# Adding the score mask on VectorE, fused with the maximum, instead of by identity matmuls on TensorE

## The chip, the cores and the metric

The kernel runs on the 8 cores of one Trainium2 chip. Its time is device microseconds of the slowest core. Four of the eight cores carry work (cores 2, 6, 0 and 4 own batch rows 0 to 3), the other four end after some 64 us. Core 4 owns the last row and is the slowest: its span is 1892.6 us. Times of the kernel before, in three runs: median 1891.33 us, lowest 1885.28, highest 1896.46.

## The reference, cut to what matters

Four layers follow each other, each `x = x + attention(norm(x)) * silu(ffn(norm(x)))`, for 4 rows of 1024 tokens with 128 channels. The attention of layer 0 is a band: a query sees the 250 keys up to itself. That of layer 1 is causal. Both have 16 heads of 8 channels:

```
# layer 0 (after a rotary turn of q and k)
delta = pos[:, None] - pos[None, :]
mask = (delta >= 0) & (delta < 250)
scores = einsum('bhtd,bhsd->bhts', q, k) * 8 ** -0.5
attn = softmax(where(mask, scores, min), axis=-1)
# layer 1
mask = tril(ones((S, S)))
attn = softmax(where(mask, scores, -1e9) / sqrt(8), axis=-1)
```

Layer 2 has capacity-bounded experts that need the tokens of the rows ahead counted, which is why a core computes layers 0 and 1 of other rows too. Layer 3 is a state-space block and local attention.

## The kernel before, in words

**Rows and batches.** A core computes layers 0 and 1 for up to four rows, one row after the other in one phase per layer; core 4 does four rows (the third one only to its first half). `attention_layer` (L897) lays out both phases. The 16 heads go in four groups of four heads, and the queries of a row in two halves of 512, so a phase has *batches* of (group, half): on core 4 there are 7 halves times 4 groups, 28 batches in each layer, 16 on a first half and 12 on a second.

**Two passes over the scores.** The first pass finds the largest score of each query, so that the exponential of the second can be taken with it subtracted. For each tile of 128 queries TensorE multiplies q by the keys into one of four PSUM banks named `mx` (a *fill*, L1262), with the keys in runs of up to 512. A bank holds four heads where the run is 128 keys wide, two where it is 256, and one where it is 384 or 512. VectorE takes the maximum of a whole bank with one `tensor_reduce` into `mhalf` (L1324). In a band batch on a first half there is one fill 128 wide, two 256 wide and eight 384 wide; on a second half sixteen 384 wide. In a causal batch there are, for either half, 1, 2, 4 and 4 masked fills of width 128, 256, 384 and 512, and on a second half 16 unmasked ones of width 512 beside them.

**The masks of the first pass.** Keys that a query must not see are lowered by 1e30 before the maximum: a matmul of the identity with a bf16 mask is accumulated on the bank, behind each head's own matmul (L1265). `max_masks` (L977) lists the pieces: one of 128 columns in a causal fill that reaches the diagonal; in a band fill of 384 columns one of 134 and one of 128, in one of 256 columns one of 6 and one of 128, and in one of 128 columns one of 128.

**The chain of the maxima.** When all fills of a batch are reduced, VectorE combines them into `mrow` (L1330), TensorE transposes that (L1274), VectorE makes three bf16 parts of its negative (`neg`, L1336 to L1343), and SyncE moves them by DMA beside q in `qs`. The second pass of the batch waits for these DMAs. It computes the scores transposed into `ps_st` (L1199, its mask at L1228 is not touched here), ScalarE takes the exponential (L1291), and TensorE multiplies by the values into `ps_o` (L1185).

**The order.** Each engine's program is written out by `weave`, which merges generators by a planned time. The plan takes the cost of a block of scores (`block_cost`), of a fill (`fill_cost`, L990) and of a reduction (`reduce_cost`, L994), and sets the length of each batch from them. The fills of the next batch are put between the scores of this one. The four `mx` banks go around a ring that fills share with the transposes, the projections of the next row (`L703`, `L712`) and the other branch of the layer (in layer 1 the experts, L1931 and L1958, accumulated by VectorE at L1900); `open_bank` makes TensorE wait until the bank's last reader is done, and each engine executes its program in order.

Of the kernel before, what the change touches and what calls it, by code (L numbers as in the profile page):

```python
# [17 lines left out]
BF16 = mybir.dt.bfloat16  # L18
U32 = mybir.dt.uint32
I32 = mybir.dt.int32  # L20
ALU = mybir.AluOpType
ACT = mybir.ActivationFunctionType
AX = mybir.AxisListType

B, T, C = 4, 1024, 128
P = 128
NT = T // P
HALF = 512
# [6 lines left out]
EDGE = 2 * P - CONTEXT  # L35
# [116 lines left out]
def constants():  # L152

    q, k = np.arange(P)[:, None], np.arange(P)[None, :]
    later = np.where(k > q, -BIG, 0.0)
    far1 = np.where(P + q - k >= CONTEXT, -BIG, 0.0)
    far2 = np.where(2 * P + q - k >= CONTEXT, -BIG, 0.0)
    masks = [("later_qk", later), ("later_kq", later.T), ("band_qk", np.concatenate([far2, far1, later], 1)),
# [17 lines left out]
MASKS = "later_qk"  # L176
# [15 lines left out]
class Net:  # L192
# [31 lines left out]
    n = 0  # L224
# [687 lines left out]
def attention_layer(net, mode, scale, proj, ffns, arrivals=(), departures=(), halves=None):  # L912
# [7 lines left out]
    nc = net.nc  # L920
    rows = len(ffns)
    form = net.form
    R = form.rows
    paired = form.groups == 2
# [17 lines left out]
    for e, (g, hf) in enumerate(batches):  # L942
        opens.append(len(blocks))
        for kt in range(NT):
            lo, hi = queries_of(kt)
# [11 lines left out]
    for e, (g, hf) in enumerate(batches):  # L957
        row = []
        for t in range(4 * hf, 4 * hf + 4):
            lo, hi = keys_of(t)  # L960
            for i, k0 in enumerate(range(lo, hi, HALF)):
                k1 = min(hi, k0 + HALF)
# [14 lines left out]
    def max_masks(t, k0, k1):  # L977
        lo, hi = keys_of(t)
        if mode == "causal" and k1 == hi:
            return [(net.later_qk, 0, P, hi - P - k0, hi - k0)]  # L980
        if mode == "band":
            at = 3 * P - (hi - lo)
            return [(net.band_qk, max(a, at), z, max(a, at) - at, z - at) for a, z in ((0, P + EDGE), (2 * P, 3 * P)) if z > at]
        return []
# [5 lines left out]
    def fill_cost(f):  # L990
        t, k0, k1, h, n, i = f
        return n * ((k1 - k0) / 2400 / form.groups + 0.06 * len(max_masks(t, k0, k1)))

    def reduce_cost(f):  # L994
        return (f[4] * (f[2] - f[1]) + (150 if paired else 62)) / 960
# [108 lines left out]
    with net.phase("att", names + proj.names + several) as (S, blk):  # L1104
# [135 lines left out]
        def maxima(pe):  # L1240
            for i, (at, kind, e, n) in enumerate(side):
# [3 lines left out]
                if kind == "fill":  # L1245
# [13 lines left out]
                    masks = max_masks(t, k0, k1)  # L1259
                    for j in range(heads):  # L1260
                        row, lane = form.lane(h0 + j)
                        last = nc.tensor.matmul(bank[:, j * w:(j + 1) * w], qs[g % net.stacks][row:row + R, hf, lane, (t - 4 * hf) * P:(t - 4 * hf + 1) * P],  # L1262
                                                ks[g % net.stacks][row:row + R, lane, k0:k1], start=True, stop=not masks)
                        for k, (m, a, z, c0, c1) in enumerate(masks):
                            last = nc.tensor.matmul(bank[:, j * w + c0:j * w + c1], net.ident_bf, m[:, a:z], start=False,  # L1265
                                                    stop=(k == len(masks) - 1))
# [37 lines left out]
        def reductions(dve):  # L1304
# [4 lines left out]
            for i, (at, kind, e, n) in enumerate(side):  # L1309
# [9 lines left out]
                elif kind == "fill":  # L1319
                    t, k0, k1, h0, heads, part = fills[e][n]  # L1320
                    dve.wait_ge(S["mx_full"], i + 1)
                    if n == 0 and e >= 2:
                        dve.wait_ge(S["combined"], e - 1)
                    nc.vector.tensor_reduce(mhalf[:, e % 2, h0:h0 + heads, t - 4 * hf, part],  # L1324
                                            bank[:, 0:heads * (k1 - k0)].rearrange("p (n w) -> p n w", n=heads),
                                            AX.X, ALU.max).then_inc(S["mx_used"], 1)
# [2260 lines left out]
def build(nc, x, prior, flags, valid, out, packs, streams, consts, const_where, local):  # L3587
    ctx = ExitStack()
    with ctx:
# [24 lines left out]
        bf = {n: net.sbuf(n + "_bf", [P, const_where[n][1]], BF16) for n in ("ident", "later_qk", "later_kq", "local_qk", "local_qk0")}  # L3614
# [12 lines left out]
        with ExitStack() as early:  # L3627
            for i in range(2):
                resident[i] = early.enter_context(nc.sbuf_tensor(f"w{i}", [P, packs[i][0].shape[1]], F32))
            for n in ("band_qk", "band_kq"):  # L3630
                bf[n] = early.enter_context(nc.sbuf_tensor(n + "_bf", [P, const_where[n][1]], BF16))
            places[:0] = [(resident[i], packs[i][1]) for i in range(3)]
            net.ident_bf, net.later_qk, net.later_kq, net.band_qk, net.band_kq, net.local_qk, net.local_qk0 = (
                bf[n][:, :] for n in ("ident", "later_qk", "later_kq", "band_qk", "band_kq", "local_qk", "local_qk0"))
# [291 lines left out]
```

## Time and profile before

| core 4 | us |
|---|---|
| profiled execution, span (the page gives no other time of it) | 1892.6 |
| median of three runs | 1891.33 |
| PE busy over the span | 1561.7 (83%) |
| DVE busy | 1081.2 (57%) |
| ACT busy | 894.2 (47%) |
| layer 0 attention phase with its fills | 68 to 560 |
| layer 1 attention phase with its fills | 618 to 1476 |
| the rest behind them | 1476 to 1892.6 |

The page's chain of waits covers only the last instructions (an update at the very end), so the two phases are read by windows and by groups of instructions. PE is TensorE's matmuls, PEld its weight loads, DVE VectorE, ACT ScalarE, POOL GpSimd. The duration of a matmul includes its way through the array; how long one holds the engine is read from the distance between two starts.

### The profile page before, as it was taken

How to read it: one execution, taken by the hardware profiler on the slowest of the kernel's cores; microseconds unless marked ns; L12 is line 12 of the kernel's file. 1: busy time of each engine (PE TensorE's matmuls, PEld its weight loads, DVE VectorE, ACT ScalarE, POOL GpSimd, SP SyncE). 2: the span in 40 equal slices, each digit the busy share in tenths (PEclk: the TensorE clock that was granted, in tenths of full speed). 3: DMA queues.
4: the chain of work that ended last, by engine and by line, in shares of the span. 5: the costliest groups of instructions: out<-in, count | busy, mean ns of one | idle time of the engine just before them, and what ended most of it. 6: DMA issues, size and time to landing. Idle time of an engine off the chain costs nothing. (4 is left out here: it accounts for less than half of the span.)

```text
span 1892.6 us, 33488 instructions; the slowest of 8 cores (62.7 to 1892.6 us)
## 1 busy us (share of the span) xinstructions
PE 1561.7 (83%) x12525; PEld 960.4 (51%) x12525; DVE 1081.2 (57%) x2620; ACT 894.2 (47%) x2036; POOL 236.2 (12%) x250
## 2 busy tenths in 40 slices
PE   1788998877996788888888989889989736898986
PEld 0555656545663444444454545554544424566564
DVE  1776775565663745656645547455554353686564
ACT  0355554533554255445545554435445523346364
POOL 0311020030002102000110002001000000460410
PEclk9799999877998799989889989987999957999999
DMA  5312212223310201211002111220110200141130
GB/s 146 95 28 72 52 27 72 52 48 84 87 28 20 77 1 26 71 26 27 13 15 71 26 27 26 71 50 2 27 26 1 90 2 10 46 104 32 43 91 15
DMA packets 62381, 86.35 MB, mean 46 GB/s; under 512 B 13664, under 2 KB 39392, under 8 KB 60896
## 3 DMA queue, kind: packets, MB, share of 16 engines
q1 hardware_dynamic: 60160, 81.40, 16.5%
q10 hardware_dynamic: 2016, 2.36, 0.5%
q8 instruction: 110, 1.80, 0.4%
q14 instruction: 95, 0.78, 0.1%
HBM read 52.89 MB, written 17.30 MB: 37 GB/s over the span
## 5 line engine op out<-in xcount | busy, mean ns | idle before, releaser
L1291 ACT ACTIVATE prob<-ps_st 128x384 f32<-128x384 f32 (+3 forms) x1184 | 474.9, 446 | 644.8 <-PE ps_st L1228 581.7
L1324 DVE TENSOR_REDUCE mhalf<-mx 128x1 f32<-128x384 f32 (+3 forms) x868 | 505.9, 619 | 360.6 <-PE mx L1265 299.0
L1262 PE MATMUL mx<-ks,qs 72*128 72x384 bf16 (+3 forms) x1088 | 336.7, 350 | 97.6 <-DVE g_tok L1900 44.7
L1199 PE MATMUL ps_st<-qs,ks 75*128 75x384 bf16 (+3 forms) x1184 | 343.2, 321 | 23.1 <-ACT prob L1291 12.3
L1185 PE MATMUL ps_o<-prob,vst 128*32 128x128 f32 (+3 forms) x2784 | 238.2, 430 | 0.0
L1262 PEld LDWEIGHTS mx<-ks,qs 72*128 72x128 bf16 x1088 | 112.5, 105 | 206.6 <-issue 63.9
L1199 PEld LDWEIGHTS ps_st<-qs,ks 75*128 75x128 bf16 x1184 | 118.7, 102 | 124.1 <-ACT prob L1291 71.5
L1958 PE MATMUL mx<-stream 128*128 128x128 f32 x1024 | 155.8, 297 | 3.3 <-DVE g_tok L1900 3.2
L1958 PEld LDWEIGHTS mx<-stream 128*128 128x128 f32 x1024 | 139.2, 206 | 35.5 <-issue 27.5
L1228 PE MATMUL ps_st<-band_kq_bf,ident_bf 128*128 128x128 bf16 (+1 forms) x880 | 129.9, 221 | 0.0
L1931 PE MATMUL mx<-xn_ch,stream 128*128 128x512 f32 x256 | 119.5, 614 | 2.6 <-ACT stream L1917 2.6
L1265 PE MATMUL mx<-band_qk_bf,ident_bf 128*128 128x134 bf16 (+2 forms) x832 | 121.4, 228 | 0.0
L1373 POOL COPY vst<-v_tok 128x256 f32<-128x256 f32 x32 | 13.5, 425 | 748.9 <-PE ps_o L1185 747.7
L1228 PEld LDWEIGHTS ps_st<-band_kq_bf,ident_bf 128*128 128x128 bf16 x880 | 89.5, 102 | 26.3 <-issue 9.7
L1265 PEld LDWEIGHTS mx<-band_qk_bf,ident_bf 128*128 128x128 bf16 x832 | 87.1, 106 | 29.2 <-issue 8.6
L1228 PE MATMUL ps_st<-later_kq_bf,ident_bf 128*128 128x128 bf16 x448 | 96.5, 230 | 0.0
L1265 PE MATMUL mx<-later_qk_bf,ident_bf 128*128 128x128 bf16 x448 | 96.0, 238 | 0.0
L1185 PEld LDWEIGHTS ps_o<-prob,vst 128*32 128x32 f32 x2784 | 61.4, 111 | 61.9 <-issue 28.1
L1900 DVE SCALAR_TENSOR_TENSOR g_tok<-mx,ffn_small,g_tok 128x128 f32<-128x128 f32 x256 | 73.7, 342 | 31.1 <-PE mx L1958 30.1
L1917 ACT ACTIVATE stream<-mx,w 128x512 f32<-128x512 f32 x128 | 81.6, 690 | 9.7 <-PE mx L1931 7.2
L1931 PEld LDWEIGHTS mx<-xn_ch,stream 128*128 128x128 f32 x256 | 48.1, 196 | 59.3 <-issue 37.9
L3230 ACT ACTIVATE v_tok<-ps,nm,lrq 128x128 f32<-128x128 f32 x128 | 56.5, 452 | 6.6 <-DVE nm L3347 6.6
(405 smaller groups left out, 2155.0 us busy)
## 6 DMA issues: line engine op xcount, KB each, us to landing
qs<-q_scr SPq DMA_DIRECT2D x186, 96.0 KB
ks<-k_scr SPq DMA_DIRECT2D x90, 192.0 KB
lkt<-o SPq DMA_DIRECT2D x64, 64.0 KB, 2.0
k_scr<-stream SPq DMA_DIRECT2D x15, 256.0 KB, 3.2
k_scr<-part SPq DMA_DIRECT2D x15, 256.0 KB, 4.3
stream<-stream SPq DMA_DIRECT2D x3, 1025.0 KB, 7.0
lve<-lv SPq DMA_DIRECT2D x6, 512.0 KB, 5.1
qs<-neg SPq DMA_DIRECT2D x168, 4.0 KB, 1.8
```

The costliest lines, as they stand in the source:

```text
L1185: last = nc.tensor.matmul(ps_o[32 * h:32 * h + 32, a - hf * HALF:z - hf * HALF], vst[:, g % 2, kt, h, :], prob[:, b % PROBS, h, a - q0:z - ...
L1199: return nc.tensor.matmul(score_bank(GH * b + n)[:, 0:q1 - q0], ks[g % net.stacks][row:row + R + 3, lane, kt * P:(kt + 1) * P], qs[g % net ...
L1228: last = nc.tensor.matmul(ps_st[:, (GH * b + n) % 3, c0:c1], net.ident_bf, m[:, a:z], start=False, stop=(j == len(masks) - 1))
L1262: last = nc.tensor.matmul(bank[:, j * w:(j + 1) * w], qs[g % net.stacks][row:row + R, hf, lane, (t - 4 * hf) * P:(t - 4 * hf + 1) * P], ks ...
L1265: last = nc.tensor.matmul(bank[:, j * w + c0:j * w + c1], net.ident_bf, m[:, a:z], start=False, stop=(k == len(masks) - 1))
L1291: nc.scalar.activation(prob[:, b % PROBS, h, 0:q1 - q0], ps_st[:, u % 3, 0:q1 - q0], ACT.Exp, scale=scale).then_inc(S["exped"], 1)
L1324: nc.vector.tensor_reduce(mhalf[:, e % 2, h0:h0 + heads, t - 4 * hf, part], bank[:, 0:heads * (k1 - k0)].rearrange("p (n w) -> p n w", n=h ...
L1900: nc.vector.scalar_tensor_tensor(out=self.out_tok[:, t, :], in0=self.bank_of("outp", self.row, u)[:, j * C:(j + 1) * C], scalar=gate[:, t, ...
L1917: nc.scalar.activation(self.h[:, i, j, :], self.bank_of("hid", self.row, 2 * self.EACH * k + n), ACT.Gelu, bias=self.net.W(f"l1_b1_{e}", s ...
L1931: nc.tensor.matmul(bank, W(f"l1_w1_{e}")[:, j * P:(j + 1) * P], self.src_ch[:, c * HALF:(c + 1) * HALF], start=True, stop=True).then_inc(S ...
L1958: last = nc.tensor.matmul(bank[:, t * C:(t + 1) * C], self.h[:, i, j, t * P:(t + 1) * P], W(f"l1_w2_{e}", self.HB, j), start=(j == 0), sto ...
L3230: nc.scalar.activation(pr[:, g, i, :], ps[:, t % 2, g, i, :], ACT.Exp, bias=nm[:, u % 4, i:i + 1], scale=norm[t][:, i // 2, g, i % 2:i % 2 ...
```

## The change

The mask matmuls of the first pass go. The reduction of a masked fill becomes one `tensor_tensor_reduce` for each head: it reads the head's part of the bank and a bf16 mask of the same width, adds them, writes the sum back over the bank, and writes the largest of the sums to `mhalf`. An unmasked fill keeps its `tensor_reduce`. For the causal layer a table of 512 columns, 384 zeros and then the triangle, takes the place of the triangle of 128. The planner's costs follow: a fill has no mask term, and a masked reduction costs 80 cycles on top of the columns of each head, where it cost 62 a bank.

```diff
-    masks = [("later_qk", later), ("later_kq", later.T), ("band_qk", np.concatenate([far2, far1, later], 1)),
+    masks = [("causal_qk", np.concatenate([0.0 * far1, 0.0 * far1, 0.0 * far1, later], 1)), ("later_kq", later.T), ("band_qk", np.concatenate([far2, far1, later], 1)),
...
-    def max_masks(t, k0, k1):
+    def max_mask(t, k0, k1):
         lo, hi = keys_of(t)
         if mode == "causal" and k1 == hi:
-            return [(net.later_qk, 0, P, hi - P - k0, hi - k0)]
+            return net.causal_qk[:, HALF - (k1 - k0):HALF]
         if mode == "band":
-            at = 3 * P - (hi - lo)
-            return [(net.band_qk, max(a, at), z, max(a, at) - at, z - at) for a, z in ((0, P + EDGE), (2 * P, 3 * P)) if z > at]
-        return []
+            return net.band_qk[:, 3 * P - (hi - lo):3 * P]
+        return None
...
-        return n * ((k1 - k0) / 2400 / form.groups + 0.06 * len(max_masks(t, k0, k1)))
+        return n * (k1 - k0) / 2400 / form.groups
...
-        return (f[4] * (f[2] - f[1]) + (150 if paired else 62)) / 960
+        return (n * (k1 - k0) + (150 if paired else 62 if max_mask(t, k0, k1) is None else 80 * n)) / 960
...
-                    masks = max_masks(t, k0, k1)
                     for j in range(heads):
                         row, lane = form.lane(h0 + j)
                         last = nc.tensor.matmul(bank[:, j * w:(j + 1) * w], qs[g % net.stacks][row:row + R, hf, lane, (t - 4 * hf) * P:(t - 4 * hf + 1) * P],
-                                                ks[g % net.stacks][row:row + R, lane, k0:k1], start=True, stop=not masks)
-                        for k, (m, a, z, c0, c1) in enumerate(masks):
-                            last = nc.tensor.matmul(bank[:, j * w + c0:j * w + c1], net.ident_bf, m[:, a:z], start=False,
-                                                    stop=(k == len(masks) - 1))
+                                                ks[g % net.stacks][row:row + R, lane, k0:k1], start=True, stop=True)
...
-                    nc.vector.tensor_reduce(mhalf[:, e % 2, h0:h0 + heads, t - 4 * hf, part],
-                                            bank[:, 0:heads * (k1 - k0)].rearrange("p (n w) -> p n w", n=heads),
-                                            AX.X, ALU.max).then_inc(S["mx_used"], 1)
+                    mask, w = max_mask(t, k0, k1), k1 - k0
+                    if mask is None:
+                        last = nc.vector.tensor_reduce(mhalf[:, e % 2, h0:h0 + heads, t - 4 * hf, part],
+                                                       bank[:, 0:heads * w].rearrange("p (n w) -> p n w", n=heads), AX.X, ALU.max)
+                    else:
+                        for j in range(heads):
+                            own = bank[:, j * w:(j + 1) * w]
+                            last = nc.vector.tensor_tensor_reduce(own, own, mask, 1.0, -3e38, ALU.add, ALU.max,
+                                                                  mhalf[:, e % 2, h0 + j, t - 4 * hf, part:part + 1])
+                    last.then_inc(S["mx_used"], 1)
```

The order on TensorE, at the first fills of layer 0 in the program of the core with four rows (`mx` is the bank of maxima, L1662 a matmul of the other branch). Before:

```order
L1262 MATMUL mx<-ks_26,qs_26 128x256
L1265 MATMUL mx<-band_qk_bf,ident_bf 128x6
L1265 MATMUL mx<-band_qk_bf,ident_bf 128x128
L1262 MATMUL mx<-ks_26,qs_26 128x256
L1265 MATMUL mx<-band_qk_bf,ident_bf 128x6
L1265 MATMUL mx<-band_qk_bf,ident_bf 128x128
```

And in the changed program, from the same bank on:

```order
L1261 MATMUL mx<-ks_26,qs_26 128x128 x4
L1665 MATMUL mx<-w,stream 128x128 x4
L1261 MATMUL mx<-ks_26,qs_26 128x256 x4
L1261 MATMUL mx<-ks_26,qs_26 128x384 x2
L1674 MATMUL mx<-w,stream 128x128 x4
```

The fills stand at the same places between the other branch's matmuls, without the masks. Further on, single fills move by a few scores.

The order on VectorE, in layer 0 of the same program, at the second batch's fills (sixteen banks of 384, each one instruction). Before:

```order
L1330 TENSOR_REDUCE mrow<-mhalf 128x16
L1336 TENSOR_SCALAR neg<-mx 16x128
L1338 SCALAR_TENSOR_TENSOR nrest<-mx,neg 16x128
L1341 CAST neg<-nrest 16x128
L1343 TENSOR_TENSOR neg<-nrest,neg 16x128
L1324 TENSOR_REDUCE mhalf<-mx 128x1 x16
L1330 TENSOR_REDUCE mrow<-mhalf 128x16
```

And in the changed program, at the end of the first batch, ahead of the same chain of the maxima:

```order
L1327 ISA mx,mhalf<-mx,band_qk_bf 128x384
L1327 ISA mhalf 128x1
L1637 TENSOR_TENSOR g_tok_25<-mx,stream 128x512
L1327 ISA mx,mhalf<-mx,band_qk_bf 128x384
L1327 ISA mhalf 128x1
L1333 TENSOR_REDUCE mrow<-mhalf 128x16
L1339 TENSOR_SCALAR neg<-mx 16x128
```

Each `tensor_tensor_reduce` is two instructions in the program: one that reads bank and mask and writes the bank, and one with no input that writes the single column of `mhalf`.

## Rows read from the trace of the kernel before

**Rows 1.** all cores: us from first to last instruction, mean granted TensorE clock.

```profile
core 0: 1851.4 us, clock 0.911
...
core 4: 1892.6 us, clock 0.900
```

**Rows 2.** attention stages, windows: us, busy (count) PE PEld DVE ACT POOL; clock, DMA share, GB/s.

```profile
68.00:560.00 492.00, 427.40 (x4448) 285.88 (x4446) 315.12 (x710) 240.21 (x598) 60.90 (x58) 0.89 0.23 59
618.00:1476.00 858.00, 754.55 (x4967) 423.91 (x4965) 484.14 (x1195) 425.06 (x827) 52.55 (x55) 0.91 0.13 32
```

**Rows 3.** instruction groups by shape: count, busy us, mean ns, idle before.

```profile
L1324 DVE TENSOR_REDUCE mhalf<-mx 128x1 f32<-128x384 f32 x432 | 226.0, 552 | 130.1 <-PE mx L1265 127.5
L1324 DVE TENSOR_REDUCE mhalf<-mx 128x1 f32<-128x512 f32 x304 | 197.2, 684 | 123.9 <-PE mx L1265 66.3 <-PE mx L1262 56.8
...
L1265 PE MATMUL mx<-band_qk_bf,ident_bf 128*128 128x128 bf16 x448 | 98.0, 231 | 0.0
...
L1265 PE MATMUL mx<-later_qk_bf,ident_bf 128*128 128x128 bf16 x448 | 96.0, 238 | 0.0
...
L1265 PE MATMUL mx<-band_qk_bf,ident_bf 128*128 128x134 bf16 x320 | 75.0, 234 | 0.0
...
L1324 DVE TENSOR_REDUCE mhalf<-mx 128x2 f32<-128x512 f32 x88 | 59.2, 686 | 37.8 <-PE mx L1265 37.6
...
L1324 DVE TENSOR_REDUCE mhalf<-mx 128x4 f32<-128x512 f32 x44 | 30.4, 690 | 68.8 <-PE mx L1265 67.5 <-DVE neg L1343 1.3
...
L3230 ACT ACTIVATION_READ_ACCUMULATOR v_tok<-ps,nm,lrq 128x1 f32 x128 | 25.6, 200 | 0.0
```

**Rows 4.** timeline of PE in layer 0: start us, us, line, tiles, count, idle before.

```profile
209.51 0.28 PE L1265 MATMUL mx<-band_qk_bf,ident_bf 128*128 128x134 bf16 x2
209.62 0.33 PE L1199 MATMUL ps_st<-qs,ks 75*128 75x384 bf16 x1
```

**Rows 5.** timeline of PE in layer 1.

```profile
908.34 0.22 PE L1265 MATMUL mx<-later_qk_bf,ident_bf 128*128 128x128 bf16 x1
908.39 0.38 PE L1199 MATMUL ps_st<-qs,ks 75*128 75x512 bf16 x1
```

**Rows 6.** timeline of DVE in layer 0.

```profile
250.75 0.55 DVE L1324 TENSOR_REDUCE mhalf<-mx 128x1 f32<-128x384 f32 x1
251.21 0.68 DVE L719 COPY xn_ch<-mx 128x512 f32<-128x512 f32 x1
```

**Rows 7.** timeline of DVE in layer 1.

```profile
905.32 0.16 DVE L1769 FIND_INDEX8 ffn_small<-top,ffn_small 128x8 uint32<-128x8 f32 x1
905.40 0.67 DVE L1324 TENSOR_REDUCE mhalf<-mx 128x4 f32<-128x512 f32 x1
905.99 0.08 DVE L1769 MATCH_VALUE_LOAD ffn_small<-top,ffn_small 128x8 f32 x1
```

**Rows 8.** layer 0 in windows of 20 us: first, fullest and last with DVE above 14.

```profile
70.00:90.00 20.00, 16.59 (x108) 11.66 (x106) 14.73 (x32) 3.90 (x7) 1.80 (x1) 0.68 0.54 154
...
130.00:150.00 20.00, 18.62 (x200) 11.29 (x202) 18.23 (x33) 10.84 (x30) 9.17 (x8) 1.00 0.01 3
...
470.00:490.00 20.00, 18.39 (x221) 13.39 (x216) 14.61 (x32) 9.35 (x26) 2.94 (x3) 1.00 0.43 114
```

**Rows 9.** waits in layer 0: engine, line, awaited, us in total, times, longest.

```profile
PEld mx L1262 <- DVE mhalf L1324: 10.7, 28, 3.0
```

**Rows 10.** waits in layer 1.

```profile
PEld mx L1262 <- DVE g_tok L1900: 57.0, 37, 2.5
...
PEld mx L1262 <- DVE mhalf L1324: 34.0, 75, 1.4
```

**Rows 11.** timeline of PE behind the first maxima of layer 0.

```profile
77.18 0.37 PE L1274 MATMUL mx<-table,mrow 128*16 128x128 f32 x1 [1.78 <-DVE mrow L1330]
77.34 0.53 PE L1262 MATMUL mx<-ks,qs 72*128 72x384 bf16 x1
```

**Rows 12.** timeline of DVE in the load stage.

```profile
18.38 0.22 DVE L278 CAST later_qk_bf<-masks 128x128 bf16<-128x128 f32 x1
```

More of the change, by code:

```diff
@@ L173, in constants @@
     return [(n, np.asarray(a, np.float64).astype(np.float32)) for n, a in parts + masks]
-MASKS = "later_qk"
+MASKS = "causal_qk"
 def local_tables():
@@ L991, in fill_cost @@
         t, k0, k1, h, n, i = f
-        return n * ((k1 - k0) / 2400 / form.groups + 0.06 * len(max_masks(t, k0, k1)))
+        return n * (k1 - k0) / 2400 / form.groups
     def reduce_cost(f):
-        return (f[4] * (f[2] - f[1]) + (150 if paired else 62)) / 960
+        t, k0, k1, h, n, i = f
+        return (n * (k1 - k0) + (150 if paired else 62 if max_mask(t, k0, k1) is None else 80 * n)) / 960
     max_time = [sum(map(reduce_cost, r)) + 1.4 for r in fills] + [0.0]
@@ L3613, in build @@
         net.ident, net.rope_cos, net.rope_sin = K("ident"), K("rope_cos"), K("rope_sin")
-        bf = {n: net.sbuf(n + "_bf", [P, const_where[n][1]], BF16) for n in ("ident", "later_qk", "later_kq", "local_qk", "local_qk0")}
+        bf = {n: net.sbuf(n + "_bf", [P, const_where[n][1]], BF16) for n in ("ident", "later_kq", "local_qk", "local_qk0")}
         net.top = net.sbuf("top", [P, NT, 8])
@@ L3629, in build @@
                 resident[i] = early.enter_context(nc.sbuf_tensor(f"w{i}", [P, packs[i][0].shape[1]], F32))
-            for n in ("band_qk", "band_kq"):
+            for n in ("causal_qk", "band_qk", "band_kq"):
                 bf[n] = early.enter_context(nc.sbuf_tensor(n + "_bf", [P, const_where[n][1]], BF16))
             places[:0] = [(resident[i], packs[i][1]) for i in range(3)]
-            net.ident_bf, net.later_qk, net.later_kq, net.band_qk, net.band_kq, net.local_qk, net.local_qk0 = (
-                bf[n][:, :] for n in ("ident", "later_qk", "later_kq", "band_qk", "band_kq", "local_qk", "local_qk0"))
+            net.ident_bf, net.causal_qk, net.later_kq, net.band_qk, net.band_kq, net.local_qk, net.local_qk0 = (
+                bf[n][:, :] for n in ("ident", "causal_qk", "later_kq", "band_qk", "band_kq", "local_qk", "local_qk0"))
             x_prior = early.enter_context(nc.sbuf_tensor("x_prior", [P, PRIOR, NT, C], F32))
```

## The prediction

> **What bounds the kernel now.** I read the cores first: core 4 ends last, core 0 ends 41 us earlier, and both run the changed phases [rows 1]; core 0 has six halves where core 4 has seven, so it should gain or lose about six sevenths of what core 4 does, and core 4 stays the one that counts. The profiled span is 1892.6 us and the median of the runs 1891.3, so I work on the span and take 1.3 us off at the end. Next the windows of the two phases [rows 2]: in layer 0 TensorE is busy 427 of 492 us and VectorE 315, in layer 1 it is 755 of 858 and 484. So TensorE is the fuller engine in both, and VectorE has room on average, less of it in layer 0 (64%) than in layer 1 (56%). The groups say who waits at the place of the change: VectorE's reductions sat idle for 130, 124, 38 and 69 us before them, mostly until a mask matmul was done [rows 3]. The reverse wait exists too. The weight loads of fills waited 10.7 us for reductions in layer 0 [rows 9], and in layer 1 34.0 us for reductions and 57.0 us for the experts' accumulation on VectorE [rows 10]. Windows of 20 us show that the average misleads: in nine of the 25 windows of layer 0 VectorE is above 14 us, and at worst at 18.2 of 20 [rows 8].
>
> **What TensorE loses.** A pair of masks (134 and 128 columns) holds TensorE from 209.51 to 209.62, 0.11 us [rows 4]; a single one in layer 1 from 908.34 to 908.39, 0.05 us [rows 5]. The busy times of the groups (98 + 75 + 96 us) are too high a price, since the durations of 0.23 us overlap [rows 3]. Layer 0 has 320 pairs (35 us), 128 more of 128 columns (at 0.055, 7 us) and the rest of its 832, 64 of 6 columns, which I put at half a single one (2 us): 44 us, at a mean clock of 0.89 [rows 2] about 49. Layer 1 has 448 at 0.05, 22 us, at a clock of 0.91 about 25. In all 74 us come off TensorE. Their weight loads go with them and lie beside the matmuls in these distances.
>
> **What VectorE gains in work.** Before, one instruction served a bank: 0.46 us from start to start at 384 columns [rows 6] and 0.59 at 512 [rows 7], which is 1.0 ns a column and some 0.07 us fixed. 676 of the 868 reductions are masked: 44 of four heads, 88 of two, 432 of 384 columns, and 112 of the 304 of one run of 512 (192 stay, 16 in each of 12 second halves). They become 896 pairs of an addition with maximum and a read-out of one column. No fused operation and no read-out on VectorE stands in this trace, so I bound it.
> - Cheap end: the main instruction runs at the reduction's rate and the read-out hides. Then only the split of a bank into heads costs: 4 x 0.20 - 0.59 = 0.21 us for four heads, 0.07 for two, nothing for one: 16 x 0.21 + 32 x 0.07 = 6 us in layer 0, 28 x 0.21 + 56 x 0.07 = 10 in layer 1.
> - Dear end: nothing overlaps. The main instruction takes a reduction's full duration (0.29, 0.42, 0.55, 0.68 us by the slope between 552 and 684 ns), the read-out the 0.20 us that ScalarE's takes [rows 3]. A bank then costs 1.37, 0.65, 0.29 and 0.29 us more: 22 + 21 + 93 = 136 us in layer 0, 38 + 36 + 65 = 140 in layer 1.
> - Taken: the rate of the reduction, and a read-out of 0.08 us, which is what a small instruction on 8 columns takes from its start to the next [rows 7]. A bank costs 4 x 0.28 - 0.59 = 0.53 us more for four heads, 0.23 for two, 0.08 for one: 8 + 7 + 26 = 41 us in layer 0 (16, 32, 320 banks), 15 + 13 + 18 = 46 in layer 1 (28, 56, 224). I take this because it is nearest to VectorE's own rows; the dear end takes its read-out from another engine.
>
> The bank of a fill is shared with nobody while VectorE writes it back, so the write costs what it costs that instruction, and it is inside the bounds. The mask is one SBUF operand.
>
> The Trainium skill speaks against the overlap that I assume. Its page "VectorE: DVE Perf Modes", in the section "The DRAIN you can't avoid", has the next operation start only once the pipe is empty. By that rule the read-out would wait for the whole main instruction, and the sum would be the dear one. The trace does not bear it out for a reduction followed by a copy: the reduction lasts 0.55 us and the copy starts 0.46 us after it [rows 6]. For a read-out that needs the last element of the instruction ahead no run here shows it.
>
> **What becomes of the 74 us.** In layer 0 a third of the stretch (nine windows of 25) has VectorE at 70% or more. There 18 of the 49 us are saved and 15 us of the 41 are added on an engine nearly as full, so I count nothing. In the other 16 windows 31 us go from TensorE. A third of that I give up: a bank comes free later, the last reduction before the maxima are combined ends later, and TensorE executes in order, so every wait for a bank stops scores and values queued behind the fill and with them ScalarE's exponentials. Gain 21 us. In layer 1 25 us go from TensorE, and the 91 us that its fills wait for VectorE [rows 10] grow: in proportion to its work (484 to 530 us) by 9 us, as a queue at 62% instead of 56% of its capacity by a quarter, 23 us. I take the middle, 16, and a gain of 9 us. What is late next is the experts' accumulation, which now queues behind pairs instead of single reductions. The load stage casts 512 columns where it cast 128 in 0.22 us [rows 12] and loads 196 KB more ahead of it: 1 us at most. Moves in the order are single fills by a few scores; I cost them at nothing, since the lead of the maxima over their scores stays as planned. Sum: -21 - 9 + 1 = -29 us, a span of 1863.6, and 1862 for the median.
>
> **Rivals.**
> - *VectorE becomes the bound (slower).* The read-out waits out its main instruction, the dear end: 136 and 140 us more. Layer 0 has VectorE at 451 of 492 us; it reached 91% only in its fullest window [rows 8], and at 88% the phase lasts 512 us, 20 more than now. In layer 1 VectorE is at 624 of 858 (73%), and the 91 us of waits grow by 26 (in proportion) to 95 us (as a queue); with 60, less 25, that is +35. Sum +20 + 35 + 1 = 56 us, about 1947; halfway between taken and dear it would be some 1905. It decides from the point where VectorE's addition passes about 170 us in all, 0.17 us for a pair's extra cost. For it: the waits at [rows 10], the second instruction in the order, and the skill's rule. Against it: the overlap at [rows 6]. Chance 0.25.
> - *All of it is gained.* VectorE waits for TensorE before most of its fills [rows 3], and if its added work falls into those waits, the full 74 us come off: 1818. Against it stand the nine full windows. Chance 0.15.
> - *The gain is eaten.* TensorE waits more often, and its clock answers: behind a wait of 1.78 us for the maxima a fill matmul of 384 columns takes 0.53 us, at 1.2 GHz [rows 11], where a score matmul of 384 columns takes 0.33 at 2.4 GHz [rows 4]. If the mean clock falls by 0.02 to 0.03 in layer 0 and 0.015 in layer 1, the remaining 378 and 730 us of TensorE stretch by about 11 and 12 us, which leaves 1885. A pair cost in the middle of the bounds gives the same. Chance 0.15.
>
> **How the numbers follow.** My forecast has 0.45, 1845 to 1880. Within 0.5% (about what a measurement of this kernel can tell from no change) is 1882 to 1901. Faster has the forecast and the full gain, 0.60; the same 0.15; slower 0.25. The range reaches from near the full gain, 1820, to between the middle and the dear end, 1925.
>
> **What would show it.** In the changed profile the mask matmuls are gone, and TensorE's busy time in the two phases is down by far more than 74 us by its overlapping durations. The first thing to read is the distance from one main instruction to the next at 384 columns: 0.54 us supports the forecast, 0.46 the full gain, 0.75 the slower case. VectorE's busy share should be about 72% in layer 0. Waits of fills for VectorE should grow in layer 1 from 91 to about 107 us, and VectorE's wait for fills should shrink. If layer 0 gains less than layer 1, the argument by windows is wrong; if the clock of either phase falls by more than 0.02, the third rival is at work.

## The result and the profile after

The changed kernel takes 1910.67 us (median of 17 runs, 1894.08 to 1925.78) against 1891.33 of the kernel before: a ratio of 1.0109, 95% interval 1.0083 to 1.0135. The forecast was 1862 us, faster. The time lies inside the stated range of 1820 to 1925, but on the other side of no change: the change costs about 20 us.

The profiled execution of the changed kernel fell into a slower state that some executions are in (span 1922.7 us), so the ratios and the mean clocks below leave that state out, and beside the changed kernel's windows stand those of `old_plan`, an experiment with the same instructions in the order of before, whose profile is in the usual state (1905.6 us on core 4).

The page of the changed kernel, busy times of each engine over the span:

```profile
span 1922.7 us, 32043 instructions; the slowest of 8 cores (62.6 to 1922.7 us)
...
PE 1565.4 (81%) x11245; PEld 908.3 (47%) x11245; DVE 1126.3 (59%) x3736; ACT 896.7 (47%) x2036; POOL 236.0 (12%) x250
```

TensorE has 1280 matmuls fewer and is busy as long as before (1561.7 us then). VectorE is busy 45 us longer. The cores of the changed kernel, as in [rows 1]:

```profile
core 0: 1877.6 us, clock 0.870
...
core 4: 1922.7 us, clock 0.854
```

Core 4's clock was 0.900 and core 0's 0.911 before. So the work left on TensorE runs slower. The two phases, by windows that begin some 5 us before the first fill of layer 0 and some 19 us before that of layer 1, and end with the phase's last exponential (us; then busy us and count of PE, PEld, DVE, ACT and POOL; then TensorE's clock, DMA share and GB/s), before:

```profile
62.00:577.00 515.00, 447.93 (x4662) 298.35 (x4662) 324.75 (x728) 253.64 (x634) 65.69 (x63) 0.89 0.23 58
600.00:1502.00 902.00, 794.83 (x5216) 444.90 (x5216) 499.94 (x1255) 452.32 (x884) 64.13 (x64) 0.91 0.13 34
```

and after:

```profile
62.00:569.00 507.00, 424.66 (x3825) 254.43 (x3825) 344.54 (x1257) 254.13 (x634) 67.13 (x63) 0.84 0.23 59
593.00:1531.00 938.00, 820.85 (x4758) 435.69 (x4757) 526.49 (x1842) 453.58 (x880) 63.67 (x64) 0.84 0.13 33
```

and in `old_plan`:

```profile
62.00:575.00 513.00, 428.32 (x3832) 255.86 (x3832) 346.10 (x1256) 254.61 (x637) 67.42 (x63) 0.84 0.23 58
600.00:1513.00 913.00, 802.25 (x4774) 429.07 (x4772) 526.30 (x1842) 453.78 (x884) 62.38 (x63) 0.87 0.13 34
```

Against before, layer 0 is 8 us shorter in the changed kernel's profile and 2 us in `old_plan`'s. Layer 1, with 448 matmuls fewer, is 36 us longer in the first and 11 us in the second. The clock fell by 0.05 in layer 0, and by 0.07 and 0.04 in layer 1. VectorE gained some 20 and 27 us of busy time. A phase varies from profile to profile: layer 0 with the program of before took 506 to 521 us in four profiles (`before`, `no_masks_l1`, `both_l1`, `layer1_only`), so a difference of a few us between two profiles says nothing by itself.

What a pair costs is read from the timeline of VectorE at the first fills of layer 0 (start, duration, line, tiles):

```profile
70.28 0.33 DVE L1327 CUSTOM_DVE_ANT_0 mx<-mx,band_qk_bf 128x128 f32<-128x128 f32 x1
...
70.53 0.33 DVE L1327 CUSTOM_DVE_ANT_0 mx<-mx,band_qk_bf 128x128 f32<-128x128 f32 x1
...
71.16 0.46 DVE L1327 CUSTOM_DVE_ANT_0 mx<-mx,band_qk_bf 128x256 f32<-128x256 f32 x1
...
71.54 0.46 DVE L1327 CUSTOM_DVE_ANT_0 mx<-mx,band_qk_bf 128x256 f32<-128x256 f32 x1
...
72.31 0.59 DVE L1327 CUSTOM_DVE_ANT_0 mx<-mx,band_qk_bf 128x384 f32<-128x384 f32 x1
72.82 0.14 DVE L1327 DVE_READ_ACCUMULATOR2_ANT mhalf<- 128x1 f32 x1
72.82 0.59 DVE L1327 CUSTOM_DVE_ANT_0 mx<-mx,band_qk_bf 128x384 f32<-128x384 f32 x1
```

The read-out and the next main instruction carry the same start, so the read-out holds nothing up by itself. From main to main it is 0.25, 0.38 and 0.51 us for 128, 256 and 384 columns. The prediction had 0.28, 0.41 and 0.54, so a pair is cheaper than was priced. A bank of 384 went from 0.46 us [rows 6] to 0.51, one of four heads from 0.59 to 1.00, one of two from 0.59 to 0.76.

### The profile page after: what moved, and what is told of

Same layout as the page of the kernel before. It is cut to its first block and busy times, and to the rows that moved or that the text cites. A ratio compares the mean times of both kernels' runs of the same rounds, so it can differ in the third digit from the quotient of the medians.

```text
span 1922.7 us, 32043 instructions; the slowest of 8 cores (62.6 to 1922.7 us)
## 1 busy us (share of the span) xinstructions
PE 1565.4 (81%) x11245; PEld 908.3 (47%) x11245; DVE 1126.3 (59%) x3736; ACT 896.7 (47%) x2036; POOL 236.0 (12%) x250
## 5 line engine op out<-in xcount | busy, mean ns | idle before, releaser
L1261 PE MATMUL mx<-ks,qs 72*128 72x384 bf16 (+3 forms) x1088 | 329.3, 378 | 117.7 <-DVE g_tok L1903 59.2
L1199 PE MATMUL ps_st<-qs,ks 75*128 75x384 bf16 (+3 forms) x1184 | 370.5, 342 | 20.6 <-ACT prob L1287 11.4
L1327 DVE CUSTOM_DVE_ANT_0 mx<-mx,causal_qk_bf 128x128 f32<-128x128 f32 (+1 forms) x448 | 211.0, 515 | 202.4 <-PE mx L1261 201.4
L1327 DVE CUSTOM_DVE_ANT_0 mx<-mx,band_qk_bf 128x384 f32<-128x384 f32 (+1 forms) x448 | 213.0, 528 | 80.9 <-PE mx L1261 78.3
L1185 PE MATMUL ps_o<-prob,vst 128*32 128x128 f32 (+3 forms) x2784 | 254.3, 456 | 0.0
L1261 PEld LDWEIGHTS mx<-ks,qs 72*128 72x128 bf16 x1088 | 104.8, 111 | 244.6 <-issue 77.4
L1322 DVE TENSOR_REDUCE mhalf<-mx 128x1 f32<-128x512 f32 x192 | 123.2, 684 | 50.5 <-PE mx L1261 50.0
L1228 PE MATMUL ps_st<-band_kq_bf,ident_bf 128*128 128x128 bf16 (+1 forms) x880 | 140.0, 232 | 0.0
L1327 DVE DVE_READ_ACCUMULATOR2_ANT mhalf<- 128x1 f32 x896 | 126.5, 141 | 0.0
L1228 PEld LDWEIGHTS ps_st<-later_kq_bf,ident_bf 128*128 128x128 bf16 x448 | 49.1, 110 | 24.4 <-issue 14.9
```

Source lines behind the costliest of these rows:

```text
L1185: last = nc.tensor.matmul(ps_o[32 * h:32 * h + 32, a - hf * HALF:z - hf * HALF], vst[:, g % 2, kt, h, :], prob[:, b % PROBS, h, a - q0:z - ...
L1199: return nc.tensor.matmul(score_bank(GH * b + n)[:, 0:q1 - q0], ks[g % net.stacks][row:row + R + 3, lane, kt * P:(kt + 1) * P], qs[g % net ...
L1228: last = nc.tensor.matmul(ps_st[:, (GH * b + n) % 3, c0:c1], net.ident_bf, m[:, a:z], start=False, stop=(j == len(masks) - 1))
L1322: last = nc.vector.tensor_reduce(mhalf[:, e % 2, h0:h0 + heads, t - 4 * hf, part], bank[:, 0:heads * w].rearrange("p (n w) -> p n w", n=he ...
L1327: last = nc.vector.tensor_tensor_reduce(own, own, mask, 1.0, -3e38, ALU.add, ALU.max, mhalf[:, e % 2, h0 + j, t - 4 * hf, part:part + 1])
```

## The experiments

The clock of the whole core 4 is given with each, from its profiled execution; some of these executions lie 10 us or more off the median of their kernel (`before_warm` 14 us below it, `both_l1` 13, `layer1_narrow` 14), so where a clock carries an argument, the mean over a kernel's executions stands beside it. "Before" is the kernel before on the same chip. Two theories stood against each other at the start: A, TensorE loses work and is granted 2.4 GHz for less of the time, so that the freed time does not come out; and B, VectorE's pairs hold up TensorE, and the lower clock follows from the waits.

### The order, and each half of the exchange alone

`old_plan` keeps the new instructions and puts back the planner's costs, so the order is the old one:

```diff
-        return n * (k1 - k0) / 2400 / form.groups
+        return n * ((k1 - k0) / 2400 / form.groups + 0.06 * len(max_masks(t, k0, k1)))
...
-        return (n * (k1 - k0) + (150 if paired else 62 if max_mask(t, k0, k1) is None else 80 * n)) / 960
+        return (n * (k1 - k0) + (150 if paired else 62)) / 960
```

> The changed kernel with the planner's costs of before, so that every engine's order is that of before but for the masks. Theory A (the granted clock: TensorE loses work, is granted 2.4 GHz for a smaller share of the time, and what is left runs slower): 1900 to 1915 us with a clock of about 0.865 on core 4, as the changed kernel, since the order is no part of it. Theory B (VectorE: the pairs hold banks and the chain of maxima for longer, TensorE waits for them, and the lower clock only follows from these waits): also 1900 to 1915. Theory C (the order moved): back to 1890 or below. This run tells C from the other two.

Measured: 1901.1 us, ratio 1.0093 (1.0060 to 1.0125), clock 0.864. The changed kernel's 1.0109 lies inside that interval: the order is not the cause. All further kernels but `after_warm` and the two with the new plan use this order.

`both` gives TensorE its masks back and leaves VectorE its pairs:

```diff
+                    masks = max_masks(t, k0, k1)
                     for j in range(heads):
                         ...
+                        for k, (m, a, z, c0, c1) in enumerate(masks):
+                            last = nc.tensor.matmul(bank[:, j * w + c0:j * w + c1], net.ident_bf, m[:, a:z], start=False,
+                                                    stop=(k == len(masks) - 1))
```

> Masks added twice: by TensorE's identity matmuls as before and by VectorE's fused pairs as in the changed kernel, in the order of before. TensorE has all its old work, VectorE all its new work. Theory A: the clock stays near that of before (0.90 in the two phases), and the time is above before only by VectorE's part, at most 10 us: about 1895 to 1900, faster than the changed kernel although it does more. Theory B: slower than the changed kernel by most of the 74 us of mask matmuls, 1940 or more.

Measured: 1908.11 us, ratio 1.0146 (1.0087 to 1.0206), clock 0.902. Theory A had 1895 to 1900 and B 1940 or more. The pairs alone cost 27 us of time over before (0.0146 of 1882), more than A allowed. But compared with `old_plan`, which differs only in TensorE's masks, all of them cost some 10 us of time (0.5%, within the width of the intervals), and the clock rises from 0.864 to 0.902 (means over the executions: 0.866 and 0.899, against 0.906 before).

`no_masks` has neither; it leaves the masks of the first pass out and so takes maxima over unseen keys too:

```diff
-                    if mask is None:
+                    if mask is None or True:
```

> No mask at all in the first pass: neither the identity matmuls nor the fused pairs, only the plain reduction of a bank, in the order of before; the maxima are then taken over keys that a query doesn't see. It gives the effect of the 74 us taken from TensorE alone. Theory A: the clock falls to about 0.87 and the time falls by less than 30 us, to 1865 or above. Theory B: the clock stays near 0.89 or above, and 50 us or more come off, 1840 or below.

Measured: 1874.58 us, ratio 0.9962 (0.9930 to 0.9994), clock 0.879. This is the number that decides the case: with the mask matmuls gone and nothing in their place, the kernel is 7 us faster, not 74. The mean clock over its executions is 0.877, against 0.906 before. What the matmuls that stayed then cost is shown by the 1184 score matmuls, which are the same in every kernel (busy us, mean ns), before and in `no_masks`:

```profile
L1199 PE MATMUL ps_st<-qs,ks 75*128 75x384 bf16 (+3 forms) x1184 | 343.2, 321 | 23.1 <-ACT prob L1291 12.3
...
L1208 PE MATMUL ps_st<-qs,ks 75*128 75x384 bf16 (+3 forms) x1184 | 357.9, 331 | 24.9 <-ACT prob L1296 13.6
```

With the masks back and the pairs on (`both`) they take 342.4 us, with the pairs alone (`old_plan`) 365.8.

`pe_twice` has every mask matmul twice:

```diff
-                    masks = max_masks(t, k0, k1)
+                    masks = 2 * max_masks(t, k0, k1)
```

> The kernel before with every mask of the first pass added twice by TensorE: 74 us more of the same small matmuls, nothing else changed. Theory A: the clock rises to 0.92 or more, and the kernel pays less than half of the 74 us, 1925 at most. Theory B: the clock is as before and the whole 74 us are paid where TensorE is the bound, 1950 or more.

Measured: 1921.26 us, ratio 1.0214 (1.0173 to 1.0255), clock 0.916 (mean over the executions 0.914, against 0.906 before). It pays 40 of 74 us, between theory A, which had less than half, and theory B, which had all. The mask is not free in this direction; the two phases of this kernel show where:

```profile
62.00:601.00 539.00, 480.19 (x5493) 338.40 (x5492) 330.76 (x727) 254.72 (x634) 65.58 (x62) 0.92 0.22 55
625.00:1527.00 902.00, 801.98 (x5654) 463.96 (x5652) 499.96 (x1254) 452.05 (x881) 63.66 (x64) 0.93 0.13 34
```

On core 4 layer 0 is 24 us longer than before, and layer 1 with 448 more matmuls takes 902 us, what it took before, at a clock of 0.93 instead of 0.91. Core 0 does not follow: its layer 1 took 1027 us against 1006, at a clock of 0.88 against 0.89.

### Work that nothing reads

`before_warm` and `after_warm` put four matmuls of 512 columns on the free bank before TensorE waits for the combined maxima:

```diff
                 elif kind == "max":
+                    if not paired:
+                        keep_clock(net, bank, 4)
                     pe.wait_ge(S["combined"], e + 1)
```

> The kernel before, with four matmuls of 512 columns that nothing reads on the free bank of each batch's maxima, in front of TensorE's wait for the combined maxima (56 waits; some 0.9 us each at 2.4 GHz, 48 us in all). Theory A (lost work is paid back by the granted clock): the low-clock time of the phases (111 and 160 us before) shrinks by 30 us or more, and the time stays within 10 us of before or falls. Theory B (work on TensorE is paid in full): up to 48 us slower where the dummies outlast the wait, some 20 us at least.

Measured: 1907.86 us, ratio 1.0109 (1.0072 to 1.0147), clock 0.918 (mean over the executions 0.909, against 0.903 before). That is 20 us slower, as theory B had it, and against theory A.

> The changed kernel with the same four matmuls that nothing reads in front of each wait for the combined maxima. Theory A: the clock on core 4 rises from 0.865 to 0.88 or more, and the time is that of the changed kernel or up to 15 us less. Theory B: 20 us or more above the changed kernel.

Measured: 1915.52 us, ratio 1.0118 (1.0063 to 1.0173), clock 0.875. The changed kernel itself has 1.0109, so matmuls that were put at some 48 us cost nothing on it that can be measured (the interval reaches about 10 us to either side), while they cost 20 us on the kernel before. The clock stayed just below the 0.88 of theory A. The changed kernel has room on TensorE that the kernel before has not.

### One layer alone

`layer0_only` and `layer1_only` choose by layer who adds the mask:

```diff
+                    masks = [] if mode == "band" else max_masks(t, k0, k1)
...
-                    if mask is None:
+                    if mask is None or mode != "band":
```

> Only layer 0 has its masks added by VectorE's pairs; layer 1 keeps the identity matmuls, in the order of before. In the profiles so far layer 0's phase took 513 us so changed against 515 before, layer 1's 913 against 900. Expected by both theories: within 8 us of before. A clear loss would say that the fused pairs cost most in the layer where VectorE is fullest.

Measured: 1877.48 us, ratio 0.9930 (0.9893 to 0.9966), clock 0.889. Faster than before, by more than was expected.

> Only layer 1 has its masks added by VectorE's pairs; layer 0 keeps the identity matmuls, in the order of before. Expected: 10 to 20 us slower than before, nearly all that the whole change costs; the clock in layer 1's phase at about 0.87 against 0.91.

Measured: 1906.23 us, ratio 1.0082 (1.0042 to 1.0122), clock 0.880. Layer 1 is where the change loses.

### Two causes by two layers

Four kernels take TensorE's masks off, or put VectorE's pairs on, in one layer only. `no_masks_l1`, with `no_masks_l0` as its mirror:

```diff
+                    masks = [] if mode == "causal" else max_masks(t, k0, k1)
...
-                    if mask is None:
+                    if mask is None or True:
```

> Layer 1 takes its maxima over unmasked scores by plain reductions (25 us less on TensorE, nothing more on VectorE), layer 0 as before. Theory A (the granted clock gives back what is taken off): within 5 us of before, clock in layer 1 at 0.88 against 0.91. Theory B (TensorE's work counts in full): 20 us or more faster.

Measured: 1888.01 us, ratio 1.0060 (1.0026 to 1.0095), clock 0.890. It is slower than before, which neither theory had.

> Layer 0 takes its maxima over unmasked scores by plain reductions (49 us less on TensorE), layer 1 as before. The profiles of the kernel without any mask had this phase 13 to 22 us shorter on cores 0 and 4. Theory A: 10 to 20 us faster than before. Theory B: 35 us or more.

Measured: 1873.14 us, ratio 0.9948 (0.9915 to 0.9981), clock 0.884. That is 10 us faster, as theory A had it.

`both_l1`, with `both_l0` as its mirror:

```diff
+                    masks = max_masks(t, k0, k1)
...
-                    if mask is None:
+                    if mask is None or mode == "band":
```

> In layer 1 the masks are added twice, by TensorE and by VectorE's pairs; layer 0 as before. It shows what the pairs alone cost in layer 1, with TensorE's work and its clock as before. Theory V (the loss of layer 1 is VectorE's added work): 15 to 25 us slower than before. Theory A alone: at most 5 us slower.

Measured: 1903.94 us, ratio 1.0139 (1.0089 to 1.0189), clock 0.904. That is 26 us, at the upper end of theory V. But TensorE's clock was not as before: the mean over the executions is 0.898, against 0.906.

> In layer 0 the masks are added twice, by TensorE and by VectorE's pairs; layer 1 as before. What the pairs alone cost in layer 0: the profiles of the kernel with both in both layers had the phase 3 us longer or less. Expected 0 to 8 us slower than before. If it is 15 us or more, layer 0 pays for VectorE as layer 1 does.

Measured: 1883.42 us, ratio 1.0022 (0.9990 to 1.0053), clock 0.904.

| ratio to before | layer 0 | layer 1 | both layers |
|---|---|---|---|
| TensorE's masks off, no pairs | 0.9948 | 1.0060 | 0.9962 |
| pairs on, TensorE's masks kept | 1.0022 | 1.0139 | 1.0146 |
| pairs instead of masks | 0.9930 | 1.0082 | 1.0093 |

In layer 0 the exchange pays: 10 us come out of TensorE's 49, and the pairs cost 4 (by the interval, between nothing and 10). In layer 1 it does not. The masks' 25 us do not come out at all (the kernel without them is even 11 us slower than before), and the pairs cost 26. The columns do not quite add up to the last one; the intervals are some 0.4% on either side.

Layer 1's phase, in the order before (above), `no_masks_l1`, `both_l1` and `layer1_only`. First without masks:

```profile
595.00:1496.00 901.00, 795.02 (x4758) 426.33 (x4758) 498.88 (x1254) 452.10 (x881) 63.77 (x64) 0.88 0.13 34
```

With masks and pairs:

```profile
592.00:1502.00 910.00, 797.39 (x5220) 445.59 (x5223) 527.20 (x1842) 452.45 (x883) 63.70 (x64) 0.91 0.13 34
```

With pairs instead:

```profile
605.00:1524.00 919.00, 801.58 (x4760) 430.83 (x4760) 526.22 (x1843) 452.73 (x882) 64.24 (x64) 0.87 0.13 34
```

TensorE's busy time is 795 us before and 795 without the masks. The lower level of the clock, 1.2 GHz, is half the upper, so a phase of 902 us at 0.91 loses what TensorE could have done in 81 us at full clock, and 901 us at 0.88 lose 108. The difference, 27 us, is more than the 22 us at full clock that the masks took. With pairs and no masks the loss is 0.13 of 919, 119 us. In layer 0 the same sum reads 515 x 0.11 = 57 us before and 499 x 0.15 = 75 without masks: 18 of the 44 us went that way there. The window of `no_masks_l0`:

```profile
62.00:561.00 499.00, 423.90 (x3830) 254.17 (x3830) 318.72 (x728) 253.53 (x636) 67.03 (x63) 0.85 0.24 60
```

One profile of each is thin for such a sum. The same sum as a mean over a kernel's executions, on core 4, against the kernel before on the same chip (mean of span x (1 - clock), and mean span, which differs by a few us from what the ratios of medians give):

| us at full clock | work of the masks | lost to the low clock | both together | span |
|---|---|---|---|---|
| `no_masks_l0` | -44 | +32 | -12 | -9 |
| `no_masks_l1` | -22 | +36 | +14 | +9 |
| `no_masks` | -66 | +54 | -12 | -8 |
| `old_plan` | -66 | +78 | +12 | +20 |
| `both_l0` | 0 | 0 | 0 | +6 |
| `both_l1` | 0 | +17 | +17 | +23 |
| `pe_twice` | +66 | -11 | +55 | +41 |

What is left between the last two columns is a change in the time for which TensorE stood idle, and VectorE's added work can only show there or in the lost clock. So the slower layer 1 without masks is no separate riddle: more was lost to the low clock (36 us) than the masks had taken (22). And most of what the pairs cost in layer 1 goes the same way, 17 of 23 us, though TensorE's own work was not touched there. The clock is thus not set by the amount of TensorE's work alone. This is a sum of what was measured and does not say why the clock fell.

And what waited in layer 1. Fills' weight loads for the experts' accumulation and for reductions, in `layer1_only` (us in total, times, longest); L1900 is L1916 here, the plain reduction L1335, the pairs L1340:

```profile
PEld mx L1271 <- DVE g_tok L1916: 61.6, 37, 2.5
...
PEld mx L1271 <- DVE mhalf L1335: 22.7, 49, 1.6
PEld mx L1271 <- DVE mhalf L1340: 13.7, 30, 1.7
```

The first wait grew from 57.0 [rows 10] to 61.6 us, and all of them from 91 to 98 us. That is no more than in `no_masks_l1`, which has no pairs (58.3 and 40.5 us). The pairs cost more than these named waits show: in `both_l1` 26 us of time for 27 us of work on an engine that is busy 58% of the phase (527 of 910 us).

### Which banks

`layer1_wide` takes pairs in layer 1 only for one head a bank, `layer1_narrow` only for four and two heads, both with layer 0 in full; `layer0_wide` has pairs only on the 384-column banks of layer 0.

```diff
+                    masks = max_masks(t, k0, k1) if mode == "causal" and k1 - k0 < 384 else []
...
-                    if mask is None:
+                    if mask is None or mode == "causal" and k1 - k0 < 384:
```

> Layer 0 with all its masks by VectorE's pairs; in layer 1 only the fills of 384 and 512 columns (one head a bank, 224 banks, VectorE's work up by 0.05 us each, 12 us) have theirs so, those of 128 and 256 keep the identity matmuls. Order of before. Layer 0 alone gave -0.7% and both layers in full +0.9%. Theory S (the loss in layer 1 comes from the split of a bank into heads, 22 of the 34 us of added VectorE work): within 5 us of layer 0 alone, about 1878. Theory R (it comes from every bank that is held for a read-out longer, and from masks taken off TensorE): more than half of layer 1's loss, about 1892 or more.

Measured: 1883.44 us over all eleven executions, ratio 0.9955 (0.9914 to 0.9995), clock 0.889 (mean over the executions 0.887).

> The complement: layer 0 in full by pairs; in layer 1 only the fills of 128 and 256 columns (four and two heads a bank, 84 banks, VectorE's work up by 0.41 and 0.18 us each, 22 us) by pairs, those of 384 and 512 with identity matmuls. Theory S: most of layer 1's loss, about 1893. Theory R: about 1883 or less.

Measured: 1895.81 us, ratio 1.0042 (1.0008 to 1.0077), clock 0.883 (mean over the executions 0.876). This one is near the 1893 of theory S, and the wide kernel just outside its 5 us. From layer 0 alone (0.9930), the wide banks of layer 1 add 0.25% and the narrow ones 1.1%. The two kernels take the same number of mask matmuls off layer 1, 224 each, so the difference between them is VectorE's. Most of the loss is in the banks that are split into heads, where a bank's VectorE time grows by 0.41 and 0.17 us (21 us in all, against 11 from the wide banks' 0.05). Whether the split matters or only the amount of VectorE's work, these two runs do not tell. The clock is lower in the kernel with more work on VectorE, at the same work on TensorE.

> Layer 1 as before; in layer 0 only the fills of 384 columns (320 banks, 0.11 us of masks each off TensorE, 0.05 us each onto VectorE) by pairs, those of 128 and 256 as before. It leaves out 12 of the 30 us of VectorE's added work in layer 0 and keeps 35 of the 44 us taken from TensorE. If the exchange rate decides, it is as fast as layer 0 alone or up to 8 us faster: 1868 to 1878. If the granted clock gives everything back, it is within 5 us of before.

Measured: 1889.68 us, ratio 1.0028 (0.9989 to 1.0067), clock 0.892. It is within 5 us of before, as the granted clock alone had it, and not at the 1868 to 1878 of the exchange rate. Its repetition on another chip:

> The same kernel as layer0_wide, again: pairs in layer 0 only on fills of 384 columns. Its first time, +0.3%, was about 1% above layer 0 in full, against an expectation of the same or faster. If that was real, it comes again at +0.1 to +0.5%, and the banks of four and two heads in layer 0 gain by their pairs; if it was the spread of runs between chips, it comes at -0.3% or below.

Measured: 1881.6 us, ratio 1.0009 (0.9974 to 1.0044), clock 0.895. The +0.1% lies at the end that would call the first result real. So in layer 0 it is the other way round: the gain goes when the narrow banks keep their matmuls, though the 384-column ones carry 35 of the 44 us. Its layer 0 phase took 492 us in the profile, no longer than in the faster kernels, and its layer 1 phase 909 us, as in the first run, where the other kernels with the same layer 1 program took 899 to 905. I have no mechanism for it.

### A version that beats both

`layer0_new_plan` takes the pairs in layer 0 only and the planner's new costs there:

```diff
-        return n * (k1 - k0) / 2400 / form.groups
+        return n * ((k1 - k0) / 2400 / form.groups + 0.06 * (0 if mode == "band" else len(max_masks(t, k0, k1))))
...
-        return (n * (k1 - k0) + (150 if paired else 62 if max_mask(t, k0, k1) is None else 80 * n)) / 960
+        return (n * (k1 - k0) + (150 if paired else 62 if mode != "band" or max_mask(t, k0, k1) is None else 80 * n)) / 960
```

> Layer 1 as before; layer 0 in full by pairs, with the planner's new costs for layer 0 (no mask term in a fill, 80 cycles a head in a reduction). It tells the order's part in layer 0: in the profiles layer 0's phase took 507 us with the new plan against 513 with that of before. Expected within 6 us of layer 0 alone, on the faster side: 1872 to 1880.

Measured: 1871.68 us, ratio 0.9913 (0.9876 to 0.9950), clock 0.887.

> The same kernel as layer0_new_plan, again, as the candidate that beats both kernels: layer 0 by pairs with the planner's new costs, layer 1 as before. First time -0.9%. Expected -0.6 to -1.1%.

Measured: 1864.42 us, ratio 0.9877 (0.9831 to 0.9924), clock 0.894. It was faster than the kernel before both times, by 0.9 and 1.2%, the second time by a little more than was expected. Its layer 0 phase on core 4:

```profile
62.00:559.00 497.00, 413.88 (x3824) 250.67 (x3824) 341.90 (x1256) 253.14 (x633) 65.49 (x63) 0.86 0.24 60
```

## Why the prediction was wrong

**The bound.** The reading that TensorE is the fuller engine was right, and so was core 4. What did not follow is that time taken from it comes out: busy time is measured at whatever clock is granted, so a busy share of 88% at a mean clock of 0.91 does not say that the phase shortens with the work.

**What TensorE loses, the step that failed.** The count and the 44 and 22 us at full clock stand as they were read. The step turned them into 74 us of time by dividing by the mean clock of before, as if the clock stayed. `no_masks` measured what the work is worth: 7 us of time for the 74 (0.4%, interval 0.1 to 0.7%), 10 in layer 0 and nothing in layer 1. The clock did not stay: over the whole core its mean fell from 0.906 to 0.877, a loss of 54 us at full clock where 66 us of work had gone. TensorE's busy time, which the prediction wanted down by far more than 74 us, was the same as before in the changed kernel. After all deductions for VectorE the prediction still came to -29 us; with 7 in place of 74 and its own 45 for VectorE it would have come to +38.

**What VectorE gains in work.** The mechanism was right and the price a little high. A pair took 0.25, 0.38 and 0.51 us against 0.28, 0.41 and 0.54, which makes about 28 and 32 us instead of 41 and 46, and the windows show 20 to 27 us more busy time in each phase; VectorE's share in layer 0 became 68% where 72% was named. The Trainium skill's rule that I weighed ("VectorE: DVE Perf Modes", "The DRAIN you can't avoid") has the next operation wait for the empty pipe, and the section adds, which the prediction left out, that a next operation that is not held back starts earlier. Here a main instruction of 0.59 us is followed by the next after 0.51 with a read-out between, so for this pair the trace shows the exception and not the rule, and the dear end was never near.

**What becomes of it.** I gave up 18 + 10 us in layer 0 and 16 in layer 1 for VectorE, and 1 for the load stage. Measured with TensorE's work kept, the pairs cost 4 us in layer 0 and 26 in layer 1, 27 together. The total was not far off, the place was: I feared layer 0, because its windows are full of VectorE work [rows 8], and it hardly minded; layer 1, with VectorE at 56%, paid one for one. The waits by which I expected to see it did grow, but from 91 to 98 us where 107 was named, and as much without any pairs. Of what the pairs cost in layer 1, 17 us went with the lower clock, though TensorE's work was as before. Why the clock fell with VectorE's work is measured and not explained.

**The rivals.** "VectorE becomes the bound" had the sign and the wrong mechanism: layer 0's phase became shorter, and the read-out overlaps. "All of it is gained" is refuted by `no_masks`. "The gain is eaten" names what happened, and the sign given for it, a clock that falls by more than 0.02, is there. Its price was far too small: it let the clock fall by 0.02 to 0.03 in layer 0 and 0.015 in layer 1, where it fell by 0.05 and 0.07 in the changed kernel's profile and by 0.05 and 0.04 in `old_plan`'s (0.84 and 0.87). It was also taken for an alternative to the cost of the pairs, and both came together: -7 and +27 us, where the whole change in the old order measured +17.

**The order.** Costed at nothing, and over both layers it cost nothing that can be measured (1.0093 and 1.0109). In layer 0 alone the new plan may be worth a little (0.9930 against 0.9913 and 0.9877, within the intervals).

**What stays open.** That the clock moves with TensorE's work is measured in both directions, on core 4 of one chip and as a mean over the executions: 0.877 with no masks, 0.906 before, 0.914 with the masks twice. Downwards it takes back most of what the work was worth or more than that (54 of 66 us, 36 for 22 in layer 1), upwards far less (11 of 66). No kernel here held the clock fixed, so it is not shown that the lower clock is the cause of the lost time and not itself a result of TensorE's waits; that it also fell with VectorE's work alone speaks for a share of the latter. That dummy matmuls cost nothing on the changed kernel and 20 us on the one before fits either. Open too are the narrow banks of layer 0.

## What to carry to other kernels

Before work is moved off a TensorE that sits below full clock in its profile, measure what removing it alone gives: leave it out and time that, however wrong the output. Here it gave 7 of 74 us, and a price of 27 us paid to VectorE for it could not come back. Then do such an exchange stage by stage; the same edit was worth 0.7% in one layer and cost 0.8% in the next, and only the part that paid should stay.

## What the runs showed of the hardware

- The granted clock moved with how much TensorE had to do: over the two phases 0.84 to 0.87 with the masks moved away, 0.89 and 0.91 with them, 0.92 and 0.93 with them twice. It also fell where only VectorE had more to do (mean on core 4 from 0.906 to 0.898 in `both_l1`).
- A fused addition and maximum over a PSUM bank and a bf16 mask, written back to the bank, goes at the rate of a plain reduction (1.0 ns a column), and the read-out of its accumulator (0.14 us by its row) overlaps the next instruction; the pair costs 0.05 us more than a reduction at 384 columns.
